# Embedding slots released one by one, with running sums per k-tile in a PSUM bank

## The chip, the cores and the metric

The kernel runs on one core of a Trainium2 chip. The metric is the device time of one execution in microseconds; a version is judged by the median of several executions.

## The reference

The reference is one forward pass of a recommender (a factorization machine beside a three-layer network) on a batch of 2048:

```python
fm_first  = sum(cat_t1[f, cat_feats[:, f]]) + sum(cont_t1 * cont_feats)
E = concat([cat_t2[f, cat_feats[:, f]],                # 26 gathered rows of 64
            cont_t2 * cont_feats[:, :, None]], axis=1)   # 13 rows of 64
s = sum(E, axis=1)
fm_second = 0.5 * sum(s * s - sum(E * E, axis=1), axis=1)
deep = E.reshape(2048, 39 * 64)
h = relu(batchnorm(deep @ W1 + b1, g1, be1))             # W1: 2496 x 1024
h = relu(batchnorm(h @ W2 + b2, g2, be2))                # W2: 1024 x 512
deep_out = (h @ W3 + b3)[:, 0]
out = sigmoid(bias + fm_first + fm_second + deep_out)    # returned as [1 - out, out]
```

The batch norms take mean and variance over the whole batch. The tables have 26 x 12500 rows.

## The kernel before

The batch is cut into 8 blocks of 256 rows, two tiles of 128 rows each (`BT`). The first seven blocks run in loops on every engine; the last is written out behind them. A block's 26 categorical features are taken as 13 k-tiles (`KT`) of two features. A table row holds 65 numbers, the embedding's 64 and the first-order weight, so a k-tile is 130 columns (`PAIR`) of the buffer `emb`, which exists once: two row tiles by 13 slots of 130 columns.

*GpSimd* fetches the rows: for each slot four indirect DMAs (two row tiles, two features), 52 a block, in the order of the k-tiles (L261). Its queue is strict: a wait in it holds all later gathers. The 13 slots stand in three groups, `GROUPS = [(0, 4), (4, 8), (8, 13)]`. Before a group's first gather of block b + 1, GpSimd waits until the group's indices are staged (`idx_ready`), until VectorE has summed the group in block b (`summed`) and until ScalarE has squared it (`squared`). Those three are what frees a group's slots.

*TensorE* transposes a slot as soon as it is gathered (`transpose`, L754: two transposes of 128 x 128 into the PSUM bank `tp[k % 3]`), and then multiplies the k-tile before it (`multiply_tiles`, L763: 12 matmuls with 512 columns; `xhi` and `xlo` are stationary, W1 streams). Each product is made of three, high by high, high by low and low by high, on float32 split in two parts. *ScalarE* copies the transposed tile out as the high part (`x_high`, L300, line of `xhi`) and waits for TensorE's transposes to do so; *VectorE* subtracts it from the PSUM tile (`x_low`, L516) to get `xlo`, and frees the bank. In the first seven blocks the embeddings are stationary, so the sums come out with batch rows on partitions; at the end of a block ScalarE copies the four sum banks out (`stage`), TensorE turns them (`turn`, L786) and ScalarE stores them (`sums_out`, L330). At a block's start four matmuls (`continuous_tiles`, L835) bring in the continuous features, whose part of W1 was folded beforehand. The last block has the weights stationary (`multiply`, L791) and needs no turning.

For the factorization machine ScalarE squares a group's slots with a running total per row (`square`, L314, into `esq`), two instructions per group, behind the group's last `x_high`; VectorE sums a group's slots (`group_sum`, L523, into `part`) and copies the group's next indices (`stage_indices`, L496), both behind the group's last `x_low`. At a block's end `fm_terms` adds up the three partial sums and combines them with the continuous features' part (`misc`, in PSUM bank 7, made by `misc_products`, L824). In the last block the third group is squared and summed later, behind the first part of the hidden layer.

Behind the blocks follow the second layer (L879, 4 column blocks of 512 batch rows), its batch norm, the last layer and the sigmoid.

Of the kernel before, what the change touches and what calls it, by code (L numbers as in the profile page):

```python
# [29 lines left out]
GROUPS = [(0, 4), (4, 8), (8, KT)]  # L30
# [15 lines left out]
FM_STEPS = 8  # L46
# [4 lines left out]
def build(nc, table, cat, cont_t, cont_tab, cont_diag, w1, w2, b1_row, params, out):  # L51
# [39 lines left out]
    part = place("part", [P, len(GROUPS), BT * PAIR], f32)  # L91
    junk = place("junk", [P, (KT - 8) * P], bf16, 2)
    misc_sb = place("misc_sb", [P, BT, ROW + 1], f32)
    tot = place("tot", [P, BT, PAIR], f32)
# [6 lines left out]
    esq = place("esq", [P, TILES, len(GROUPS)], f32)  # L101
# [42 lines left out]
    with ExitStack() as ctx:  # L144
# [7 lines left out]
        misc = bank[7][:, 0:BT * 128].rearrange("p (j c) -> p j c", j=BT)  # L152
# [10 lines left out]
        idx_ready = [sem(f"idx_ready{g}") for g in range(len(GROUPS))]  # L163
        gathered = [sem(f"gathered{k}") for k in range(KT)]
        group_open = sem("group_open")
# [10 lines left out]
        squared = [sem(f"squared{g}") for g in range(len(GROUPS))]  # L176
        summed = [sem(f"summed{g}") for g in range(len(GROUPS))]
# [60 lines left out]
        @block.gpsimd  # L238
        def _(pool):

            nc.gpsimd.iota(idx_off[:, :], pattern=[[VOCAB, CAT]], base=0,
                           channel_multiplier=0).then_inc(off_made, 1)
            nc.gpsimd.memset(ident[:, :], 1.0).then_inc(ident_zero, 1)
            pool.wait_ge(ident_zero, 1)
            nc.gpsimd.affine_select(out=ident[:, :], in_=ident[:, :], compare_op=ALU.is_equal, fill=0.0,
                                    base=0, pattern=[[-1, P]], channel_multiplier=1).then_inc(ident_made, 1)
            with pool.Fori(0, BLOCKS) as b:
                for g, (k0, k1) in enumerate(GROUPS):
                    pool.wait_ge(idx_ready[g], b + 1)


                    pool.wait_ge(summed[g], b + EMPTY)
                    pool.wait_ge(squared[g], BT * b + EMPTY)

                    pool.sem_inc(group_open, 1)
                    for k in range(k0, k1):
                        for j in range(BT):
                            for half in range(2):
                                at = k * PAIR + half * ROW
                                f = 2 * k + half  # L260
                                nc.gpsimd.indirect_dma_start(  # L261
                                    out=emb[:, j, at:at + ROW], out_offset=None, in_=table,
                                    in_offset=bass.IndirectOffsetOnAxis(ap=idx_now[:, j, f:f + 1], axis=0),
                                ).then_inc(gathered[k], 16)

        @block.scalar
        def _(act):
# [4 lines left out]
            for free in (*squared, *acc_free):  # L272
                act.sem_inc(free, EMPTY)
            act.wait_ge(ctab_in, 16)
# [27 lines left out]
            def square(b, g):  # L302

                k0, k1 = GROUPS[g]
                for j in range(BT):
                    rows = emb[:, j, :].rearrange("p (k c) -> p k c", c=PAIR)[:, k0:k1, 1:1 + P]

                    if j:
                        act.wait_ge(squared[g], BT * b + (j + EMPTY))
                    elif g:  # L310
                        act.wait_ge(squared[g - 1], BT * b + (BT + EMPTY))
                    else:
                        act.wait_ge(squared[-1], BT * b + EMPTY)
                    nc.scalar.activation(  # L314
                        junk[:, 0:(k1 - k0) * P].rearrange("p (k c) -> p k c", c=P), rows, ACT.Square,
                        accum_out=esq[:, ds(b * BT + j, 1), g]).then_inc(squared[g], 1)
# [40 lines left out]
            for g, (k0, k1) in enumerate(GROUPS):  # L357
                for k in range(k0, k1):
                    x_high(b, k)
                    if k in W2HI_AT:  # L360
                        act.wait_ge(w2_in, 16 * C1)
                        for i in W2HI_AT[k]:
                            nc.scalar.activation(w2hi[:, i, :], w2raw[:, i, :], ACT.Copy).then_inc(w2hi_ready, 1)
                if g < len(GROUPS) - 1:
                    square(b, g)
# [66 lines left out]
            square(b, len(GROUPS) - 1)  # L432
# [32 lines left out]
        def _(dve):  # L465
            for free in (*summed, *split_done, misc_read, fm_step):
                dve.sem_inc(free, EMPTY)
            nc.vector.memset(eps[:, :], EPS).then_inc(eps_ready, 1)
# [7 lines left out]

            def find_rows(t0, t1):
# [5 lines left out]
                w = emb[:, 1, GROUPS[1][0] * PAIR:][:, cols]  # L483
# [9 lines left out]
            def stage_indices(g, first_tile):  # L493
                k0, k1 = GROUPS[g]
                src = idx_all[:, :].rearrange("p (t f) -> p t f", f=CAT)
                nc.vector.tensor_copy(idx_now[:, :, 2 * k0:2 * k1],  # L496
                                      src[:, ds(first_tile, BT), 2 * k0:2 * k1]).then_inc(idx_ready[g], 1)
# [3 lines left out]
            stage_indices(0, 0)  # L501
            find_rows(BT, TILES)
            for g in range(1, len(GROUPS)):
                stage_indices(g, 0)
# [14 lines left out]
            def group_sum(b, g):  # L519

                k0, k1 = GROUPS[g]
                rows = emb[:, :, :].rearrange("p j (k c) -> p j c k", c=PAIR)[:, :, :, k0:k1]
                nc.vector.tensor_reduce(part[:, g, :].rearrange("p (j c) -> p j c", c=PAIR), rows,  # L523
                                        AX.X, ALU.add).then_inc(summed[g], 1)
# [5 lines left out]
            def fm_terms(b):  # L530
# [4 lines left out]
                for g in range(len(GROUPS)):  # L535
                    dve.wait_ge(summed[g], b + (1 + EMPTY))
                nc.vector.tensor_reduce(tot[:, :, :].rearrange("p j c -> p (j c)"),
                                        part[:, :, :].rearrange("p g c -> p c g"), AX.X,
                                        ALU.add).then_inc(fm_step, 1)
                done_steps(1)  # L540

                nc.vector.tensor_tensor(ssum[:, :, :], tot[:, :, 1:1 + DIM], tot[:, :, 1 + DIM:1 + P],
                                        ALU.add).then_inc(fm_step, 1)
                nc.vector.tensor_tensor(lin0[:, :], tot[:, :, 0], tot[:, :, PAIR - 1],
                                        ALU.add).then_inc(fm_step, 1)
                done_steps(3)
                dve.wait_ge(misc_read, b + (1 + EMPTY))
                nc.vector.tensor_tensor(ssum[:, :, :], ssum[:, :, :], misc_sb[:, :, 0:DIM],
                                        ALU.add).then_inc(fm_step, 1)
                nc.vector.tensor_tensor(lin1[:, :], lin0[:, :], misc_sb[:, :, DIM], ALU.add).then_inc(fm_step, 1)  # L550
                done_steps(5)
# [5 lines left out]
                done_steps(7)  # L557
# [9 lines left out]
            with dve.Fori(0, BLOCKS - 1) as b:  # L567
                for g, (k0, k1) in enumerate(GROUPS):
                    for k in range(k0, k1):
                        x_low(b, k)  # L570
# [400 lines left out]
```

## Time and profile before

| what | value |
|---|---|
| median of three runs | 871.6 us (862.63 to 871.77) |
| the profiled execution | 873.61 us, span 871.9 us |
| TensorE matmul, busy | 556.1 us, 64% of the span |
| TensorE weight load | 423.1 us, 49% |
| VectorE | 215.5 us, 25% |
| ScalarE | 214.6 us, 25% |
| GpSimd | 393.6 us, 45% |
| granted TensorE clock, mean | 0.795 of full speed |

The span runs from the first to the last instruction; the profiled execution's own time is a little longer. Busy shares are averages over the weight load and split at the start (the first 60 us or so), the eight blocks and the layers behind them (the last 100 us). GpSimd's busy time is the issuing of gathers, not their transfer. A row of a timeline gives start, duration, engine, line, output and inputs, and in brackets how long the engine stood idle before it and what ended that; "remote" stands where no instruction of the profile that had just ended explains the end of a wait. PE rows of matmuls have modelled ends.

### The profile page before, as it was taken

To read this page: it belongs to the slowest core of one execution; us is meant where nothing else is said; L and a number is where in the kernel's file an instruction comes from. 1 tells how busy PE (TensorE), PEld (TensorE's weight loads), DVE (VectorE), ACT (ScalarE), POOL (GpSimd) and SP (SyncE) were. 2 spreads that over 40 slices of the span, in tenths; PEclk is the share of its full clock that TensorE was granted. 3 is DMA by queue.
4 is the path that set the end of the run, shared out by engine and by line. 5 is a ranking of instruction groups with operands and counts; after the bars stand their busy time and mean duration, and the time that the engine had idled before them with its cause. 6 is when DMAs were issued, how large, how long until landed. Compare 5 with 4: busy or idle time off the path is not lost.

```text
span 871.9 us, 7168 instructions
## 1 busy us (share of the span) xinstructions
PE 556.1 (64%) x2325; PEld 423.1 (49%) x2325; DVE 215.5 (25%) x451; ACT 214.6 (25%) x429; POOL 393.6 (45%) x423
## 2 busy tenths in 40 slices
PE   2336728492576349562867756827592475889998
PEld 0014516271445236351636534615372365878887
DVE  2421103030222104110301130203120131366446
ACT  2641103020111003110301130202120121268865
POOL 6771762657173744376266555671747161000000
PEclk9757958696777758695869775967786787999999
DMA  9551330223021321123032322230313121200000
GB/s 306 125 125 9 24 25 6 26 16 27 6 26 12 27 16 15 16 24 25 5 26 19 21 18 22 20 27 4 28 15 27 9 23 13 92 2 1 1 1 1
DMA packets 18026, 26.78 MB, mean 31 GB/s; under 512 B 7603, under 2 KB 7835, under 8 KB 18012
## 3 DMA queue, kind: packets, MB, share of 16 engines
q0 software_dynamic: 13312, 13.87, 20.3%
q1 hardware_dynamic: 4384, 12.66, 4.3%
q8 instruction: 8, 0.13, 0.1%
q10 hardware_dynamic: 316, 0.07, 0.0%
q14 instruction: 6, 0.05, 0.0%
HBM read 26.56 MB, written 0.02 MB: 30 GB/s over the span
## 4 chain that ended last, share of the span: by engine, by line
PE 41%; another core or an unknown queue 39%; issue 10%; ACT 5%; DVE 2%; SPq 1%; DMA 1%; ACTq 0%; DVEq 0%
PE bank L763 24%; PE bank L879 8%; PE bank L791 4%; PE bank L754 2%; ACT h L330 1%; PE bank L835 1%; ACT h L443 1%; ACT xhi L300 1%; SPq L223 1%; DVE xlo L516 1%; DMA h<-in_w 1%; ACT junk L314 1%; PE bank L786 1%; DVE h L699 0%
## 5 line engine op out<-in xcount | busy, mean ns | idle before, releaser
L261 POOL DMA_INDIRECT emb<-in_table,idx_now x416 | 392.9, 944 | 330.1 <-DVE idx_now L496 204.5
L763 PE MATMUL bank<-w1hi,xhi 128*128 128x512 f32 x364 | 175.7, 483 | 238.0 <-issue 145.2
L763 PEld LDWEIGHTS bank<-w1hi,xhi 128*128 128x128 f32 x364 | 82.4, 226 | 260.4 <-issue 148.2
L300 ACT ACTIVATE xhi<-bank 128x256 fp32r<-128x256 f32 x104 | 38.8, 383 | 555.6 <-remote 372.6
L516 DVE TENSOR_TENSOR xlo<-bank,xhi 128x256 fp32r<-128x256 f32 x104 | 43.0, 422 | 521.2 <-ACT xhi L300 297.0
L763 PE MATMUL bank<-w1lo,xhi 128*128 128x512 f32 x364 | 164.4, 452 | 0.0
L763 PE MATMUL bank<-w1hi,xlo 128*128 128x512 f32 x364 | 162.6, 447 | 0.0
L763 PEld LDWEIGHTS bank<-w1hi,xlo 128*128 128x128 f32 x364 | 81.0, 223 | 21.2
L763 PEld LDWEIGHTS bank<-w1lo,xhi 128*128 128x128 f32 x364 | 82.8, 228 | 16.3
L754 PE MATMUL bank<-ident,emb 128*128 128x128 f32 x208 | 43.0, 290 | 18.4 <-issue 18.4
L523 DVE TENSOR_REDUCE part<-emb 128x260 f32<-128x1040 f32 (+1 forms) x24 | 52.9, 2205 | 0.0
L754 PEld LDWEIGHTS bank<-ident,emb 128*128 128x128 f32 x208 | 29.9, 151 | 42.9 <-issue 31.1
L879 PE MATMUL bank<-hhi,w2hi 128*128 128x512 f32 x128 | 49.9, 390 | 0.8 <-ACT hhi L385 0.8
L879 PE MATMUL bank<-hhi,w2lo 128*128 128x512 f32 x128 | 49.8, 389 | 0.0
L835 PE MATMUL bank<-m_sb,cont_sb 14*128 14x512 f32 x56 | 38.1, 808 | 11.6 <-ACT h L330 9.0
L791 PE MATMUL bank<-xhi,w1hi 128*128 128x256 f32 x104 | 31.7, 306 | 14.5 <-DVE xlo L516 11.3
L879 PE MATMUL bank<-hlo,w2hi 128*128 128x512 f32 x128 | 38.2, 390 | 0.0
L314 ACT ACTIVATE junk<-emb 128x512 bf16<-128x512 f32 (+1 forms) x48 | 31.9, 664 | 2.7
L791 PE MATMUL bank<-xlo,w1hi 128*128 128x256 f32 x104 | 29.9, 294 | 1.1 <-issue 1.1
L791 PE MATMUL bank<-xhi,w1lo 128*128 128x256 f32 x104 | 30.4, 294 | 0.1
L564 DVE BATCH_NORM_STATS2 stats<-h x56 | 20.0, 415 | 37.1 <-ACT h L330 24.1
L637 DVE TENSOR_TENSOR hlo<-hfull,hhi 128x512 fp32r<-128x512 f32 x32 | 22.0, 690 | 28.4 <-ACT hfull L393 28.3
(89 smaller groups left out, 483.2 us busy)
## 6 DMA issues: line engine op xcount, KB each, us to landing
h<-in_w SPq DMA_DIRECT2D x13, 512.0 KB
emb<-in_table,idx_now POOLq DMA_INDIRECT x416
h<-in_w SPq DMA_DIRECT2D x1, 3072.0 KB
w2raw<-in_w SPq DMA_DIRECT2D x8, 256.0 KB, 3.8
h<-in_w SPq DMA_DIRECT2D x1, 256.0 KB
idx_all<-in_cat SPq DMA_DIRECT2D x1, 208.0 KB, 2.6
cont_sb<-in_cont_t SPq DMA_DIRECT2D x8, 13.0 KB
diag<-in_cont_diag ACTq DMA_DIRECT2D x1, 45.5 KB, 2.8
```

The lines of the kernel that those rows point to most:

```text
L261: nc.gpsimd.indirect_dma_start(out=emb[:, j, at:at + ROW], out_offset=None, in_=table, in_offset=bass.IndirectOffsetOnAxis(ap=idx_now[:, j ...
L300: nc.scalar.activation(xhi[:, s, :], tp[k % TP], ACT.Copy).then_inc(xhi_ready, 1)
L314: nc.scalar.activation(junk[:, 0:(k1 - k0) * P].rearrange("p (k c) -> p k c", c=P), rows, ACT.Square, accum_out=esq[:, ds(b * BT + j, 1), ...
L516: nc.vector.tensor_tensor(xlo[:, s, :], tp[k % TP], xhi[:, s, :].bitcast(f32), ALU.subtract).then_inc(split_done[k % TP], 1)
L523: nc.vector.tensor_reduce(part[:, g, :].rearrange("p (j c) -> p j c", c=PAIR), rows, AX.X, ALU.add).then_inc(summed[g], 1)
L564: nc.vector.bn_stats(stats1[:, c, ds(b, 1), :].rearrange("p b s -> p (b s)"), h1[:, c, ds(b * BC, BC)]).then_inc(stats1_done, 1)
L637: nc.vector.tensor_tensor(hlo[:, k, :], hfull[:, i % 2, :], hhi[:, k, :].bitcast(f32), ALU.subtract).then_inc(h_split, 1)
L754: done = nc.tensor.transpose(tp[s][:, j * P:(j + 1) * P], emb[:, j, k * PAIR + 1:k * PAIR + 1 + P], ident[:, :])
L763: done = nc.tensor.matmul(bank[i][:, :], x[:, k % XT, cols], w[:, k, channels], start=False, stop=stop and n == 2, skip_group_check=True)
L791: return nc.tensor.matmul(acc[c], w[:, k, c * P:(c + 1) * P], x[:, k % XT, :], start=False, stop=stop, skip_group_check=True)
L835: done = nc.tensor.matmul(bank[i][:, :], cont_sb[:, j * P:(j + 1) * P], m_sb[:, half * HALF:(half + 1) * HALF], start=True, stop=False, sk ...
L879: done = nc.tensor.matmul(bank2(n, m), w[:, k, cols], x[:, k, :], start=(k == 0 and i == 0), stop=(k == C1 - 1 and i == 2))
```

## The change

Slots are released one at a time. GpSimd waits before each slot's four gathers instead of before each group; the three semaphores count over all slots and blocks. So that it can, the work that frees a slot is done per k-tile: ScalarE squares slot k right behind `x_high` of k (two instructions of 128 columns), VectorE adds slot k to a running sum right behind `x_low` of k and then copies the next indices of slot k. The running sum `tot` lies in PSUM, in bank 7, and `misc` moves to the free half of bank 4, which it shares with `tp[0]`; therefore TensorE makes `misc_products` before the transposes of slot 0 instead of behind them, and waits for `misc_read` at slot 3. In the last block slots 0 to 7 are added and squared early and the other five later, as before; their squares are single, and a copy of `tot` leaves PSUM before the second layer. The count of gathers, transposes and products is unchanged.

```diff
-GROUPS = [(0, 4), (4, 8), (8, KT)]
-FM_STEPS = 8
+FM_STEPS = 7
+ADDED_EARLY = 8
...
-        misc = bank[7][:, 0:BT * 128].rearrange("p (j c) -> p j c", j=BT)
+        misc = bank[ACC_BANKS][:, BC:BC + BT * 128].rearrange("p (j c) -> p j c", j=BT)
+        tot = bank[ACC_BANKS + TP][:, 0:BT * PAIR].rearrange("p (j c) -> p j c", j=BT)
...
             with pool.Fori(0, BLOCKS) as b:
-                for g, (k0, k1) in enumerate(GROUPS):
-                    pool.wait_ge(idx_ready[g], b + 1)
-                    pool.wait_ge(summed[g], b + EMPTY)
-                    pool.wait_ge(squared[g], BT * b + EMPTY)
-                    pool.sem_inc(group_open, 1)
-                    for k in range(k0, k1):
...
+                for k in range(KT):
+                    pool.wait_ge(idx_ready, b * KT + (k + 1))
+                    pool.wait_ge(summed, b * KT + (k + 1))
+                    pool.wait_ge(squared, b * (BT * KT) + BT * (k + 1))
+                    pool.sem_inc(slot_open, 1)
...
-            def square(b, g):
...
+            def square(b, k):
+
                 for j in range(BT):
...
+                    act.wait_ge(squared, (b + 1) * (BT * KT) + (BT * k + j))
+                    nc.scalar.activation(junk[:, :], emb[:, j, k * PAIR + 1:k * PAIR + 1 + P], ACT.Square,
+                                         accum_out=esq[:, ds(b * BT + j, 1), k]).then_inc(squared, 1)
...
-                for g, (k0, k1) in enumerate(GROUPS):
-                    for k in range(k0, k1):
-                        x_high(b, k)
-                    square(b, g)
+                for k in range(KT):
+                    x_high(b, k)
+                    square(b, k)
                 cont_squares(b + 1)
...
-            square(b, len(GROUPS) - 1)
+            for k in range(ADDED_EARLY, KT):
+                square(b, k)
...
-            def group_sum(b, g):
...
+            def add_up(b, k):
+
+                rows = emb[:, :, k * PAIR:(k + 1) * PAIR]
+                if k == 0:
+                    nc.vector.tensor_copy(tot, rows).then_inc(summed, 1)
+                else:
+                    dve.wait_ge(summed, (b + 1) * KT + k)
+                    nc.vector.tensor_tensor(tot, rows, tot, ALU.add).then_inc(summed, 1)
...
-                    group_sum(b, g)
-
-                    stage_indices(g, (b + 1) * BT)
-                fm_terms(b)
...
+                    add_up(b, k)
+                    stage_indices(k, (b + 1) * BT)
+                dve.wait_ge(summed, (b + 2) * KT)
+                fm_terms(b, tot)
...
             def transpose(b, k):
                 s = k % TP
+                if k == TP:
+                    pe.wait_ge(misc_read, b + (1 + EMPTY))
...
+            misc_products(0)
             transpose(0, 0)
-            misc_products(0)
...
                 multiply_tiles(b, KT - 1)
+                misc_products(b + 1)
                 transpose(b + 1, 0)
-                misc_products(b + 1)
                 for m in range(ACC_BANKS):
                     turn(b, m)
```

On GpSimd, in the loop over blocks: before, one wait opens four, four or five slots (rows are instructions, x15 is fifteen alike; `summed0` is the semaphore of group 0).

```order
L253 ISA [waits summed0,idx_ready0]
L261 DMA emb<-in_table,idx_now 128x65 [waits squared0]
L261 DMA emb<-in_table,idx_now 128x65 x15
L261 DMA emb<-in_table,idx_now 128x65 [waits squared1,idx_ready1,summed1]
L261 DMA emb<-in_table,idx_now 128x65 x15
L261 DMA emb<-in_table,idx_now 128x65 [waits squared2,idx_ready2,summed2]
L261 DMA emb<-in_table,idx_now 128x65 x19
```

The same place in the changed kernel, its first two slots:

```order
L251 ISA [waits summed,idx_ready]
L257 DMA emb<-in_table,idx_now 128x65 [waits squared]
L257 DMA emb<-in_table,idx_now 128x65 x3
L249 REGISTER_ALU
L251 REGISTER_ALU [waits summed,idx_ready]
L257 DMA emb<-in_table,idx_now 128x65 [waits squared]
L257 DMA emb<-in_table,idx_now 128x65 x3
```

The three waits now stand before every fourth gather; the gathers keep their order.

On VectorE, in the loop over blocks, at the end of the first group: before, the sum over four slots and the copy of their indices follow the fourth `xlo`.

```order
L516 TENSOR_TENSOR xlo<-bank,xhi 128x256 [waits xhi_ready]
L523 TENSOR_REDUCE part<-emb 128x260
L496 ISA
L496 COPY idx_now<-idx_all 128x2x8
L515 REGISTER_ALU
```

In the changed kernel, for the second slot (`bank` is `tot` in PSUM):

```order
L506 TENSOR_TENSOR xlo<-bank,xhi 128x256 [waits xhi_ready]
L515 ISA
L516 TENSOR_TENSOR bank<-emb,bank 128x260 [waits summed]
L485 ISA
L485 COPY idx_now<-idx_all 128x2x2
L505 REGISTER_ALU
```

The sum and the index copy have moved behind each `xlo`, in pieces of one slot.

## Rows read from the trace of the kernel before

**Rows 1.** Chain of waits, whole run: who waited for whom, us, times, longest.

```profile
ACT xhi L300 <- remote: 372.6, 30, 20.2
...
POOL emb L261 <- DVE idx_now L496: 204.5, 16, 18.8
```

**Rows 2.** Timeline of GpSimd: start, us, instruction, and idle time before it.

```profile
88.31 0.94 POOL L261 DMA_INDIRECT emb<-in_table,idx_now  x1 [17.89 <-DVE idx_now L496]
...
127.00 0.94 POOL L261 DMA_INDIRECT emb<-in_table,idx_now  x1 [0.30 <-issue]
...
146.73 0.94 POOL L261 DMA_INDIRECT emb<-in_table,idx_now  x1 [18.79 <-DVE idx_now L496]
...
641.52 0.94 POOL L261 DMA_INDIRECT emb<-in_table,idx_now  x1 [9.37 <-DVE idx_now L496]
...
723.56 0.94 POOL L261 DMA_INDIRECT emb<-in_table,idx_now  x1 [0.30 <-issue]
```

**Rows 3.** By stage, block 0: length; PE, PEld, DVE, ACT, POOL busy (x); clock granted; DMA.

```profile
88.00:99.00 11.00, 11.00 (x52) 8.85 (x51) 1.74 (x5) 1.66 (x5) 8.25 (x9) 1.00 0.28 23
99.00:133.00 34.00, 8.35 (x32) 6.25 (x30) 2.43 (x3) 1.22 (x5) 21.93 (x24) 0.68 0.35 24
```

**Rows 4.** Timeline of ScalarE and TensorE, blocks 0 and 1, columns as rows 2.

```profile
78.09 0.66 ACT L300 ACTIVATE xhi<-bank 128x256 fp32r<-128x256 f32 x2 [19.56 <-remote]
...
93.13 0.38 PE L754 MATMUL bank<-ident,emb 128*128 128x128 f32 x2
...
93.55 0.39 ACT L300 ACTIVATE xhi<-bank 128x256 fp32r<-128x256 f32 x1 [2.63 <-issue]
...
96.14 0.38 PE L754 MATMUL bank<-ident,emb 128*128 128x128 f32 x2
...
98.11 0.38 ACT L300 ACTIVATE xhi<-bank 128x256 fp32r<-128x256 f32 x1 [4.18 <-remote]
...
117.17 0.38 ACT L300 ACTIVATE xhi<-bank 128x256 fp32r<-128x256 f32 x1 [17.22 <-remote]
...
133.27 0.66 ACT L300 ACTIVATE xhi<-bank 128x256 fp32r<-128x256 f32 x2 [15.71 <-remote]
...
139.00 0.38 PE L754 MATMUL bank<-ident,emb 128*128 128x128 f32 x2
```

**Rows 5.** Timeline of GpSimd, ScalarE and TensorE around a short pause.

```profile
481.14 0.94 POOL L261 DMA_INDIRECT emb<-in_table,idx_now  x1 [0.30 <-issue]
...
485.29 0.36 ACT L300 ACTIVATE xhi<-bank 128x256 fp32r<-128x256 f32 x1
...
487.23 0.94 POOL L261 DMA_INDIRECT emb<-in_table,idx_now  x1 [5.14 <-DVE idx_now L496]
...
493.32 0.38 ACT L300 ACTIVATE xhi<-bank 128x256 fp32r<-128x256 f32 x1 [2.65 <-issue]
...
495.91 0.38 PE L754 MATMUL bank<-ident,emb 128*128 128x128 f32 x2
...
499.18 0.38 ACT L300 ACTIVATE xhi<-bank 128x256 fp32r<-128x256 f32 x1 [5.48 <-remote]
```

**Rows 6.** The page's costliest groups: busy us, mean ns, idle before.

```profile
L516 DVE TENSOR_TENSOR xlo<-bank,xhi 128x256 fp32r<-128x256 f32 x104 | 43.0, 422 | 521.2 <-ACT xhi L300 297.0
...
L314 ACT ACTIVATE junk<-emb 128x512 bf16<-128x512 f32 (+1 forms) x48 | 31.9, 664 | 2.7
```

**Rows 7.** Timeline of TensorE at the turn into the last block.

```profile
700.98 0.38 PE L754 MATMUL bank<-ident,emb 128*128 128x128 f32 x2
...
708.84 0.69 PE L754 MATMUL bank<-ident,emb 128*128 128x128 f32 x2
...
728.90 0.58 PE L791 MATMUL bank<-xhi,w1hi 128*128 128x256 f32 x1 [7.54 <-DVE xlo L516]
```

**Rows 8.** Timeline of VectorE and GpSimd beside a group's sum.

```profile
98.87 2.05 DVE L523 TENSOR_REDUCE part<-emb 128x260 f32<-128x1040 f32 x1
...
99.54 0.94 POOL L261 DMA_INDIRECT emb<-in_table,idx_now  x1 [0.30 <-issue]
```

More of the change, by code:

```diff
@@ L162, in build @@
         idx_step = sem("idx_step")
-        idx_ready = [sem(f"idx_ready{g}") for g in range(len(GROUPS))]
+        idx_ready = sem("idx_ready")
         gathered = [sem(f"gathered{k}") for k in range(KT)]
-        group_open = sem("group_open")
+        slot_open = sem("slot_open")
         m_done, m_ready = sem("m_done"), sem("m_ready")
@@ L175, in build @@
         acc_free = [sem(f"acc_free{m}") for m in range(ACC_BANKS)]
-        squared = [sem(f"squared{g}") for g in range(len(GROUPS))]
-        summed = [sem(f"summed{g}") for g in range(len(GROUPS))]
+        squared, summed = sem("squared"), sem("summed")
         misc_full, misc_read = sem("misc_full"), sem("misc_read")
@@ L271, in _ @@
             act.dma_start(m_sb[CONT:CROWS, :], b1_row).then_inc(b1_in, 16)
-            for free in (*squared, *acc_free):
+            for free in acc_free:
                 act.sem_inc(free, EMPTY)
+            act.sem_inc(squared, BT * KT)
             act.wait_ge(ctab_in, 16)
@@ L356, in _ @@
             b = BLOCKS - 1
[L357 to L365, printed above, removed]
+            for k in range(KT):
+                x_high(b, k)
+                if k < ADDED_EARLY:
+                    square(b, k)
+                if k in W2HI_AT:
+                    act.wait_ge(w2_in, 16 * C1)
+                    for i in W2HI_AT[k]:
+                        nc.scalar.activation(w2hi[:, i, :], w2raw[:, i, :], ACT.Copy).then_inc(w2hi_ready, 1)
             act.wait_ge(eps_ready, 1)
@@ L465, in _ @@
         def _(dve):
-            for free in (*summed, *split_done, misc_read, fm_step):
+            for free in (*split_done, misc_read, fm_step):
                 dve.sem_inc(free, EMPTY)
+            dve.sem_inc(summed, KT)
             nc.vector.memset(eps[:, :], EPS).then_inc(eps_ready, 1)
@@ L672, in _ @@
             nc.vector.memset(ones[:, :], 1.0).then_inc(ones_ready, 1)
-            group_sum(b, len(GROUPS) - 1)
-            fm_terms(b)
+            rows = emb[:, :, :].rearrange("p j (k c) -> p j c k", c=PAIR)[:, :, :, ADDED_EARLY:KT]
+            chained(nc.vector.tensor_reduce(last_add[:, :, :], rows, AX.X, ALU.add))
+            chained(nc.vector.tensor_tensor(last_tot[:, :, :], last_tot[:, :, :], last_add[:, :, :], ALU.add))
+            fm_terms(b, last_tot)
             dve.wait_ge(fm_step, FM_STEPS * BLOCKS + EMPTY)
-            for g in range(len(GROUPS)):
-                dve.wait_ge(squared[g], BT * BLOCKS + EMPTY)
+            dve.wait_ge(squared, (BLOCKS + 1) * BT * KT)
             chained(nc.vector.tensor_reduce(esq_sum[:, :], esq[:, :, :], AX.X, ALU.add))
@@ L883, in products @@
                 return done
+            pe.wait_ge(summed, BLOCKS * KT + ADDED_EARLY + 1)
             for n in range(N2 - 1):
```

122 lines of the change are left out of this document (52 added, 70 removed).

## The prediction

> **What bounds the kernel now.** I read the waits first: of everything that an engine waits for, ScalarE's wait for the copy `xhi` is the largest (372.6 us in 30 waits, its releaser not seen), and GpSimd waits 204.5 us for indices, in 16 [rows 1]. Then GpSimd's timeline. It issues the gathers in bursts, 52 per block of 256 rows, one every 1.25 us inside a burst ((127.00 - 88.31) / 31), which is 64.9 us a block. The first gather of block 1 starts at 88.31 and that of block 7 at 641.52, so a block lasts 92.2 us, and GpSimd pauses for 27.3 us of it [rows 2]. Neither TensorE nor GpSimd is full. The table by stage says why: in the first 11 us of a burst TensorE ran 52 matmuls, in the next 34 us, most of the burst left, only 32, and the clock granted fell from 1.00 to 0.68 of full speed [rows 3]. TensorE is held up while gathers are being issued.
>
> The timeline gives that hold its size. The transposes at 93.13 reach ScalarE at 93.55, in time. The next ones, at 96.14, reach it only at 98.11; by then the burst is 7.8 us old. After that ScalarE gets one transposed tile in 19 us and is free again only at 133.27, 5.3 us after the burst ended (127.00 + 0.94) [rows 2, 4]. So **a burst is free for TensorE during its first 5 to 8 us, then nearly stops it until it is over**. Slots of the embedding buffer are released by TensorE's progress, so GpSimd then runs dry. A block is 64.9 us of gathers plus the pauses, and the change must be judged by how it alters the pauses.
>
> **The change part by part.** *Release by slot.* Before, a burst of 16 or 20 gathers opens when a whole group has been transposed, split, squared and summed; now four gathers open with each k-tile. The pause after a burst has two parts. First the late work of TensorE has to come through: 5.3 us after 32 gathers [rows 2, 4] and 3.2 us after 16 (482.08 to 485.29) [rows 5]. Then the slot has to be released: from ScalarE's last copy at 485.29 to the next burst at 487.23 are 1.9 us [rows 5]. In the changed kernel that chain is one copy, two squares of 128 columns (0.66 us is the mean of the long ones, so some 0.5 us each as an estimate [rows 6]), one addition and one copy of indices: I take 2.4 us, 1.9 at the least, and 2.9 with one square more on it. A pause thus costs 3.0 + 2.4 = 5.4 us after a burst of four slots, and about 4.9 after three.
>
> How many slots come per burst follows from the timeline after 133.27, which has no gathers until 146.73. Two tiles come through at once (the x2 of that row), the third is transposed at 139.00, 5.7 us later, and the fourth 3.0 us after that, by the pace of 93.13 to 96.14 [rows 4]. The new burst starts 2.4 us after the release and hurts from 5 to 8 us on, thus 7.6 to 10.2 us after the release. The third slot is safe and the fourth is on the border. Three slots per cycle are 15.0 + 4.9 = 19.9 us, 6.6 per slot; four are 20.0 + 5.4 = 25.4, 6.35 per slot. For 13 slots that is 82.6 to 86.2 us. The turn from block to block releases nothing while TensorE does the continuous part and turns the sums (700.98 to 708.84, 7.9 us [rows 7]); the slots in hand cover it in part, and I add 2 us, 0 at the least and 5.4, a whole pause, at the most. A block is then 82.6 to 91.6 us. I take **86.5**, the middle of the cycles and the 2 us, against 92.2 before.
>
> *Start.* Block 0's second and third tile reach ScalarE together at 78.09, after a wait of 19.56 us [rows 4]. From there the first slot is released, so block 1's gathers start at 78.1 + 2.4 = 80.5 and not at 88.31. The products of the continuous part, now ahead of the first transposes, push these into the same held stretch; I take it that two slots still come at 78.1.
>
> *End.* Before, the last gather ends at 724.5 and the kernel runs 147.4 us more; TensorE takes up the second tile of the last block at 728.90, and 143.0 us remain [rows 2, 7]. With slots released singly, GpSimd finishes when TensorE stands at the turn into the last block: 7.9 us to its second transposes [rows 7], 4.4 us for the first tile (between the pace of 3.0 and the 5.7 after a stall, above), then the 143.0: 155.3. This takes back 8 us of the gain.
>
> *VectorE and ScalarE.* Thirteen additions of 260 columns replace two reductions of 2.05 us and one of five tiles; the nearest row, `xlo` of 256 columns out of PSUM, is 0.42 us [rows 6], so 5.5 us a block in place of more. Ten more index copies come beside them. ScalarE makes 26 short squares for 6 long ones: 13 us for some 5. Both engines have this time free under TensorE's 3.0 us per tile: copy and squares are 1.4 us. Where two tiles come at once the second copy waits 1.0 us, under the multiplication of the first; if that cover failed it would be 4 times 1.0 us a block, 28 us in all. The waits that are new hold little: an addition waits for the one before it, with the index copy and the next `xlo` queued behind; a square for the square before it, with the next `xhi` behind; GpSimd at each slot, with only gathers behind; TensorE at its fourth transposes for a copy that VectorE makes beside the first tile. All are done a tile earlier. The squares put off behind the hidden layer grow by some 3 us on ScalarE, under TensorE's long multiplication; zero to 3 us.
>
> Beside a sum on VectorE the trace shows gathers undisturbed: the reduction at 98.87 lasted 2.05 us, and the gather issued inside it follows its forerunner by the usual 1.25 us (0.94 busy, 0.30 idle) [rows 8]. The Trainium skill (SBUF — State Buffer, SBUF: two separate sides) warns that a VectorE copy from SBUF to SBUF can lock GpSimd out while it writes descriptors. Ten more copies of some 0.2 us (an estimate from the 0.42 us of `xlo`) in seven blocks would by that rule add up to 14 us. The row speaks against it, and the sum holds none of it.
>
> *The sum.* Span = 80.5 + 7 x T - 6 (the pause, with some of the turn, that the last burst has no more behind it) + 155.3 = 229.8 + 7T, and T = 86.5 gives 835.3. The profiled execution took 1.7 us beyond its span, and 2.0 us more than the median of 871.6, so 835 stands against that median. In the same terms the kernel comes out even at T = 91.7, at 26.8 us of pauses per block.
>
> **The rivals.** *R1, the hold is not tied to the gathers.* Then single slots let GpSimd run on, a block is the 64.9 us of gathers plus at most the turn (7.9), and the time is 685 to 740. The Trainium skill's rule that engine ports and DMA ports of SBUF are apart and neither slows the other (same page and section) would have it so. Against it: the late copies set in 5 to 8 us into a burst and stop 3 to 5 us after its end [rows 2, 4, 5]. Chance 0.07.
>
> *R2, a milder hold.* If GpSimd stays behind TensorE by one slot, the bursts may be so broken up that TensorE is hardly held: T of 75 to 83, 755 to 811 us. For it: a pause of 5.1 us before 487.23 was enough for the next tiles to be in time, at 493.32 [rows 5]. Against it: TensorE needs 3.0 us a tile and the gathers 5.0, so they catch up to a steady burst. Chance 0.12.
>
> *R3, nothing gained.* The late tiles arrive in lumps, so slots do too, and the turn costs a whole pause: T of 90 to 93, 860 to 881 us. Chance 0.14.
>
> *R4, slower.* The short pause does not clear the hold, each burst hurts from its start, and only the two slots that come through at its end are released per cycle. That is 6.5 pauses of 5.4 us, 35 us a block, T = 100, 930 us; it decides from the fifth full pause on (27 us). The row at 495.91, first late at 499.18, 8.7 us into a burst that followed a short pause, speaks against it: that is as late as after a long one [rows 5]. But none of the rows shows a pause under 5 us. Chance 0.15.
>
> **How the numbers follow.** My forecast, T from 83 to 90 with three or four slots per burst, gives 811 to 860 us and has 0.52: predicted 835. The range takes it with R3, the better half of R2 and R4's beginning: 765 to 890; R1, what is left of R2 and most of R4 stay out. What a measurement of this kernel can tell from no change is about 1%, below 863 or above 880. Forecast, R1 and R2 lie below (0.71, a little of it lost at the edge), R3 mostly between, R4 above: 0.69 faster, 0.15 the same, 0.16 slower.
>
> **What the changed profile would show.** GpSimd's rows: first gather of block 1 near 80, blocks of 83 to 90 us, about four pauses of 5 us per block in place of two of 10 and 19, and bursts of 12 to 16 gathers. ScalarE's waits for `xhi` without a seen releaser: more of them, none near 20 us, fewer in total than 372.6 us. The last stretch after the gathers is longer by 8 us. I am wrong if GpSimd issues without pauses (R1), if the waits for `xhi` add up to as much as before in shorter pieces (R3), or if the bursts hold two slots (R4).

## The result and the profile after

The changed kernel takes **825.8 us** (median of 10, 824.8 to 829.1) against 874.4 for the kernel before (median of 10, 862.6 to 878.8), run on the same chip: a ratio of 0.948, 95% interval 0.945 to 0.952. The profiled execution took 826.8 us, its span is 825.1.

GpSimd's timeline after, for block 1 and the ends of the loop (of the rows that continue a burst, with 0.3 us ahead of them, only the last of the first burst and the last of all stand here; columns as [rows 2]):

```profile
80.22 0.94 POOL L257 DMA_INDIRECT emb<-in_table,idx_now  x1 [9.84 <-ACT junk L303]
...
98.98 0.94 POOL L257 DMA_INDIRECT emb<-in_table,idx_now  x1 [0.31 <-issue]
104.95 0.95 POOL L257 DMA_INDIRECT emb<-in_table,idx_now  x1 [5.03 <-ACT junk L303]
...
129.06 0.95 POOL L257 DMA_INDIRECT emb<-in_table,idx_now  x1 [4.38 <-ACT junk L303]
...
153.85 0.97 POOL L257 DMA_INDIRECT emb<-in_table,idx_now  x1 [5.10 <-DVE idx_now L485]
...
165.30 0.95 POOL L257 DMA_INDIRECT emb<-in_table,idx_now  x1 [6.72 <-DVE idx_now L485]
...
592.94 0.95 POOL L257 DMA_INDIRECT emb<-in_table,idx_now  x1 [6.34 <-DVE idx_now L485]
...
671.13 0.94 POOL L257 DMA_INDIRECT emb<-in_table,idx_now  x1 [0.30 <-issue]
```

Where [rows 2] has bursts of 32 and 20 with pauses of 18.8 and some 10 us, there are now 16, 16, 16 and 4 gathers with pauses of 4 to 5 us and one over 6 at the turn (the change from one block to the next). A block lasts (592.94 - 80.22) / 6 = 85.5 us; before it was 92.2.

One cycle after, on ScalarE, TensorE and VectorE, answers to [rows 4]:

```profile
84.02 0.38 ACT L297 ACTIVATE xhi<-bank 128x256 fp32r<-128x256 f32 x1 [3.34 <-issue]
...
90.08 0.38 ACT L297 ACTIVATE xhi<-bank 128x256 fp32r<-128x256 f32 x1 [4.85 <-PE bank L743]
...
93.88 0.38 PE L743 MATMUL bank<-ident,emb 128*128 128x128 f32 x2
...
102.82 0.38 ACT L297 ACTIVATE xhi<-bank 128x256 fp32r<-128x256 f32 x1 [11.54 <-remote]
...
103.91 0.16 DVE L485 COPY idx_now<-idx_all 128x4 int32 x1
103.92 0.36 ACT L297 ACTIVATE xhi<-bank 128x256 fp32r<-128x256 f32 x1
```

Two tiles reach ScalarE while the burst runs (84.02, 90.08), the next only at 102.82, 2.9 us after the last gather ended (98.98 + 0.94), and the fourth 1.1 us later. From 102.82 to the next gather are 2.1 us; the last release in it, the index copy, ends at 104.07, and GpSimd's gather starts 0.88 us after that. The waits after, as [rows 1]:

```profile
ACT xhi L297 <- remote: 316.0, 39, 12.9
...
POOL emb L257 <- DVE idx_now L485: 79.6, 19, 6.7
POOL emb L257 <- ACT junk L303: 77.7, 15, 9.8
```

ScalarE's waits for `xhi` without a seen releaser are more (39 for 30), shorter (12.9 at most for 20.2) and less in total (316.0 for 372.6). GpSimd waits 157.3 us for slots in place of 204.5. The new work costs what it was priced at, from the page of after: two instructions of 0.31 and 0.19 us for a square, 0.42 for an addition.

```profile
L303 ACT ACTIVATE junk<-emb 128x128 bf16<-128x128 f32 x208 | 63.9, 307 | 12.0
...
L303 ACT ACTIVATION_READ_ACCUMULATOR junk<-emb (+1 forms) x208 | 39.6, 191 | 0.0
...
L516 DVE TENSOR_TENSOR bank<-emb,bank 128x260 f32<-128x260 f32 x91 | 38.5, 423 | 0.0
```

By stage, burst and pause (columns as [rows 3]): 55 matmuls in a burst of 19 us and three in the pause; [rows 3] has 52 in the first 11 us of its burst and 32 in the next 34.

```profile
80.00:99.00 19.00, 13.30 (x55) 10.23 (x53) 2.41 (x9) 2.71 (x14) 14.20 (x16) 0.86 0.33 25
99.00:105.00 6.00, 1.29 (x3) 1.10 (x4) 1.51 (x6) 1.94 (x10) 0.97 (x2) 0.50 0.16 11
```

TensorE at the turn into the last block, after, answers to [rows 7]:

```profile
671.78 0.44 PE L743 MATMUL bank<-ident,emb 128*128 128x128 f32 x2
...
678.32 0.69 PE L743 MATMUL bank<-ident,emb 128*128 128x128 f32 x2
...
683.89 0.37 PE L780 MATMUL bank<-xhi,w1hi 128*128 128x256 f32 x1
```

The last gather ends at 672.1 as the turn begins. 6.2 us later stand the second transposes, 5.6 after those the products of the second tile, and 141.2 remain.

| term of the sum, us | predicted | measured |
|---|---|---|
| first gather of block 1 | 80.5 | 80.2 |
| block T | 86.5 | 85.5 |
| last block's gathers | T - 6 = 80.5 | 79.1 |
| from the last gather to the end | 155.3 | 153.0 |
| span | 835.3 | 825.1 |

### The profile page after: what moved, and what is told of

Read it like the earlier page. It is cut to its first block, busy times and chain, and to the rows that moved or that the text cites. A ratio compares the mean times of both kernels' runs of the same rounds, so it can differ in the third digit from the quotient of the medians.

```text
span 825.1 us, 8440 instructions
## 1 busy us (share of the span) xinstructions
PE 566.1 (69%) x2325; PEld 430.5 (52%) x2325; DVE 199.8 (24%) x601; ACT 251.1 (30%) x749; POOL 394.6 (48%) x423
## 4 chain that ended last, share of the span: by engine, by line
PE 43%; another core or an unknown queue 35%; issue 11%; ACT 6%; DVE 3%; DMA 2%; ACTq 1%; SPq 0%; DVEq 0%
PE bank L752 18%; PE bank L868 9%; PE bank L780 5%; PE bank L824 4%; ACT junk L303 3%; PE bank L743 3%; DMA h<-in_w 2%; PE bank L726 2%; PE bank L775 1%; ACT xhi L297 1%; DVE xlo L506 1%; ACT h L430 1%; PE bank L813 1%; PE bank L833 1%
## 5 line engine op out<-in xcount | busy, mean ns | idle before, releaser
L752 PE MATMUL bank<-w1hi,xhi 128*128 128x512 f32 x364 | 181.6, 499 | 196.5 <-DVE xlo L506 178.2
L297 ACT ACTIVATE xhi<-bank 128x256 fp32r<-128x256 f32 x104 | 39.9, 384 | 470.1 <-remote 316.0
L752 PE MATMUL bank<-w1lo,xhi 128*128 128x512 f32 x364 | 169.0, 464 | 0.0
L752 PE MATMUL bank<-w1hi,xlo 128*128 128x512 f32 x364 | 167.5, 460 | 0.0
L752 PEld LDWEIGHTS bank<-w1hi,xlo 128*128 128x128 f32 x364 | 83.9, 230 | 22.5
L752 PEld LDWEIGHTS bank<-w1lo,xhi 128*128 128x128 f32 x364 | 85.5, 235 | 16.8
L303 ACT ACTIVATE junk<-emb 128x128 bf16<-128x128 f32 x208 | 63.9, 307 | 12.0
L303 ACT ACTIVATION_READ_ACCUMULATOR junk<-emb (+1 forms) x208 | 39.6, 191 | 0.0
L516 DVE TENSOR_TENSOR bank<-emb,bank 128x260 f32<-128x260 f32 x91 | 38.5, 423 | 0.0
L813 PE MATMUL bank<-ctab,cont_sb 13*128 13x65 f32 x32 | 7.2, 307 | 37.7 <-issue 37.7
L824 PE MATMUL bank<-m_sb,cont_sb 14*128 14x512 f32 x56 | 31.9, 715 | 0.0
```

What stands on the lines that cost most here:

```text
L297: nc.scalar.activation(xhi[:, s, :], tp[k % TP], ACT.Copy).then_inc(xhi_ready, 1)
L303: nc.scalar.activation(junk[:, :], emb[:, j, k * PAIR + 1:k * PAIR + 1 + P], ACT.Square, accum_out=esq[:, ds(b * BT + j, 1), k]).then_inc( ...
L516: nc.vector.tensor_tensor(tot, rows, tot, ALU.add).then_inc(summed, 1)
L752: done = nc.tensor.matmul(bank[i][:, :], x[:, k % XT, cols], w[:, k, channels], start=False, stop=stop and n == 2, skip_group_check=True)
L813: nc.tensor.matmul(misc[:, j, 0:ROW], cont_sb[0:CONT, cols], ctab[:, :], start=True, stop=True)
L824: done = nc.tensor.matmul(bank[i][:, :], cont_sb[:, j * P:(j + 1) * P], m_sb[:, half * HALF:(half + 1) * HALF], start=True, stop=False, sk ...
```

## The experiments

The comparisons ran on several chips, and the kernel before differs between them (last section), so each time stands beside that of the kernel before on the same chip ("before there").

**By group again.** One part undone:

```diff
                 for k in range(KT):
-                    pool.wait_ge(idx_ready, b * KT + (k + 1))
+                    if k in (0, 4, 8):
+                        last = {0: 4, 4: 8, 8: KT}[k]
+                        pool.wait_ge(idx_ready, b * KT + last)
...
```

> The changed kernel with one thing undone: GpSimd again waits before slots 0, 4 and 8 for the whole group; sums, squares and index copies stay per slot. Theory (what counts is how the release cuts the gathers into bursts): bursts of 32 and 20 gathers come back with pauses near 18 and 10 us, the first gather of block 1 goes back to about 87, a block lasts 91 to 93 us, and the time is 860 to 878 us. Rival (the gain comes from the cheaper sums and shorter squares, or from the moved products): the time stays at 820 to 835.

872.1 us (median of 4: three at 869.3 to 875.8, one at 850.5; before there 900.6). The GpSimd timeline of the longest, one block:

```profile
185.46 0.94 POOL L259 DMA_INDIRECT emb<-in_table,idx_now  x1 [16.52 <-DVE idx_now L487]
...
210.39 0.94 POOL L259 DMA_INDIRECT emb<-in_table,idx_now  x1 [5.24 <-ACT junk L305]
...
236.30 0.96 POOL L259 DMA_INDIRECT emb<-in_table,idx_now  x1 [6.26 <-DVE idx_now L487]
```

In this run the block is back at 92.1 us. The next experiment, which keeps the release by slot, takes 826.4 us on the same chip: waiting by group again costs 46 us, or 24 against the one run at 850.5. So the release by slot gains 24 to 46 of the 74 us between 900.6 and 826.4. Where the rest comes from, the cheaper sums and squares or something else, is not shown, as the kernel before has no trace on this chip. The bursts are not those expected: 16, 16 and 20, with 16 us of pause at the turn. The same 27 us of pauses stand in other places, and block 1 starts at 93.1, not at 87.

**The running sum in SBUF.** `last_tot` is a buffer in SBUF:

```diff
-        tot = bank[ACC_BANKS + TP][:, 0:BT * PAIR].rearrange("p (j c) -> p j c", j=BT)
+        tot = last_tot[:, :, :]
```

> The changed kernel with the running sum in SBUF in place of PSUM. Theory (VectorE's sums do not touch the gathers, wherever they lie): gathers stay 1.25 us apart in a burst, a block stays at 85.5 us, 822 to 830 us. Rival (a VectorE addition with both ends in SBUF locks GpSimd out): 13 additions of some 0.4 us hold the gathers up by about 5.5 us a block, gaps between gathers over 1.5 us beside each sum, 850 to 865 us.

826.4 us (before there 900.6; ratio 0.919, interval 0.915 to 0.923). A sum inside a burst, on VectorE and GpSimd:

```profile
214.76 0.95 POOL L257 DMA_INDIRECT emb<-in_table,idx_now  x1 [0.30 <-issue]
215.19 0.42 DVE L516 TENSOR_TENSOR last_tot<-emb,last_tot 128x260 f32<-128x260 f32 x1
215.53 0.17 DVE L485 COPY idx_now<-idx_all 128x4 int32 x1
216.01 0.94 POOL L257 DMA_INDIRECT emb<-in_table,idx_now  x1 [0.30 <-issue]
```

The gather behind the sum comes after the usual 1.25 us. The lock of the Trainium skill (SBUF — State Buffer, SBUF: two separate sides), which the prediction weighed for copies from SBUF to SBUF, does not show here: the index copy at 215.53 is such a copy, and the gather at 216.01 keeps its 1.25 us beside it too. ([Rows 8], which the prediction set against the lock, shows a reduction and no copy.) And the PSUM bank is not where the gain is from.

**No gathers after block 0.** PE waits for `slot_open` in place of the data:

```diff
-                            nc.gpsimd.indirect_dma_start(
...
-                pe.wait_ge(gathered[k], 16 * 2 * BT * (b + 1))
+                pe.wait_ge(gathered[k], 16 * 2 * BT)
+                pe.wait_ge(slot_open, b * KT + (k + 1))
```

> Leaves out all gathers after block 0; the later blocks work on block 0's rows, and slots are opened in the same order. Theory (TensorE is held only while gathers are issued): blocks of 13 x 3.0 + 8 = 47 us, no wait of ScalarE for xhi with an unseen releaser over 5 us after 80 us, about 555 us in all. Rival (TensorE's own pace or its granted clock sets the block): blocks over 65 us, 680 us or more.

557.7 us in one execution (before there 900.6). The table by stage of that run (columns as [rows 3]), and ScalarE's continuous squares, one per block:

```profile
80.00:400.00 320.00, 320.00 (x1449) 248.76 (x1448) 100.97 (x371) 124.90 (x505) 0.00 (x0) 0.97 0.00 0
```

```profile
115.82 0.40 ACT L334 ACTIVATE cont_sq<-cont_sb 13x256 f32<-13x256 f32 x1
...
209.16 0.40 ACT L334 ACTIVATE cont_sq<-cont_sb 13x256 f32<-13x256 f32 x1
```

Two blocks take 93.3 us, 46.7 each, TensorE is busy without a gap at a granted clock of 0.97, and the one wait for `xhi` without a seen releaser lies at 78.4, behind block 0's gathers. Gathers hold TensorE; its own pace is 46.7 us a block.

**Short rows.** From block 1 on:

```diff
-                                out=emb[:, j, at:at + ROW], out_offset=None, in_=table,
+                                out=emb[:, j, at:at + 13], out_offset=None,
+                                in_=table.rearrange("r (q c) -> (r q) c", c=13),
```

> Leaves out four fifths of what the gathers carry: from block 1 on, each of the 128 rows of a gather brings 13 numbers (of other rows of the table) in place of 65; the count of gathers stays. Theory (TensorE is held by the gathers being issued, not by the bytes that they move): bursts and pauses as before, blocks of 83 to 87 us, 815 to 835 us. Rival (the bytes written into SBUF hold it): pauses fall away, blocks of 65 to 73 us, 680 to 740 us.

830.1 us in one execution (before there 899.4), blocks of 85.8 us with pauses as before, 5.4 us in this one:

```profile
363.27 0.94 POOL L270 DMA_INDIRECT emb<-in_table,idx_now  x1 [5.38 <-ACT junk L317]
```

A fifth of the bytes holds TensorE as much, so it is not the bytes. The number of gathers, their rows and their cadence stayed; which of these counts was not separated. The Trainium skill (SBUF — State Buffer, SBUF: two separate sides) has engines and transfers on ports of their own. That the bytes do not matter agrees; the gain that the prediction's R1 drew from it, TensorE undisturbed, does not come.

**One product of three, in the kernel before.**

```diff
-                for n, (w, x) in enumerate(((w1hi, xhi), (w1lo, xhi), (w1hi, xlo))):
+                for n, (w, x) in enumerate(((w1hi, xhi),)):
...
```

> The kernel before; leaves out two of the three products of every tile in the seven blocks (high by low and low by high), so that a tile is 6 matmuls in place of 14. Measures the hold in the long bursts. Theory A (while gathers are issued TensorE's instructions come through at a fixed rate: 19.1 us for the 14 matmuls and 14 weight loads of a tile, 0.68 us each): late copies xhi follow one another in a burst after 12 x 0.68 = 8.2 us. Theory B (the hold is a time, whatever is in the queue): 17 to 20 us as before. Under A four or five tiles come through in a burst of 32 in place of two, and a block is shorter by 5 us or more; under B by at most 3.

Late copies in the first burst of that run:

```profile
91.59 0.38 ACT L300 ACTIVATE xhi<-bank 128x256 fp32r<-128x256 f32 x1 [1.16 <-PE bank L754]
...
98.71 0.38 ACT L300 ACTIVATE xhi<-bank 128x256 fp32r<-128x256 f32 x1 [6.73 <-remote]
...
107.14 0.38 ACT L300 ACTIVATE xhi<-bank 128x256 fp32r<-128x256 f32 x1 [8.05 <-remote]
...
120.60 0.38 ACT L300 ACTIVATE xhi<-bank 128x256 fp32r<-128x256 f32 x1 [13.08 <-remote]
```

In each of the seven bursts the last three steps from copy to copy take 4.2 to 7.1, then 5.0 to 9.2, then 9.2 to 14.2 us, where [rows 4] has one of 19 (98.11 to 117.17). B is out, as none takes 17 us. A's 8.2 us is near the mean of these 21 steps (8.0), but the last one is always the slowest, so a fixed rate is not shown. So many tiles came through that the groups opened in time: unbroken bursts of 52, one pause of 25 us, 851.5 us in one execution (before there 899.4). A block of 89.4 us is only 2.8 less than the 92.2 before, where A expected 5 or more.

**Squares, sum and indices ahead.** `square(b, k)` moves ahead of `x_high(b, k)`, `add_up` and `stage_indices` ahead of `x_low`, each behind a wait for `gathered[k]`:

```diff
                 for k in range(KT):
+                    pool.wait_ge(transposed, b * KT + (k + 1))
...
+                    square(b, k)
                     x_high(b, k)
-                    square(b, k)
```

> The changed kernel with the squares, the sum and the index copy of a slot made as soon as the slot is gathered, ahead of xhi and xlo; GpSimd waits for the slot's transposes as well. Only TensorE's word is then left in the release. Theory (a pause is 2.9 us until TensorE's late work comes through plus 2.1 us of copies, squares and sum): the second part goes, pauses fall from 4.8 to about 3.2 us, a block lasts 76 to 79 us with three or four slots per burst, 755 to 785 us. Rival (a shorter pause is paid by an earlier hold, two or three slots per burst): blocks of 82 to 88 us, 800 to 840 us. Second rival (the squares ahead delay the copies xhi): slower than 826.

807.6 us (before there 900.6; ratio 0.897, interval 0.894 to 0.901), blocks of 82.9 us. GpSimd, and the copy ahead of its first row:

```profile
559.48 0.38 ACT L298 ACTIVATE xhi<-bank 128x256 fp32r<-128x256 f32 x1 [7.41 <-remote]
...
560.33 0.94 POOL L258 DMA_INDIRECT emb<-in_table,idx_now  x1 [3.92 <-ACT junk L305]
...
576.84 0.94 POOL L258 DMA_INDIRECT emb<-in_table,idx_now  x1 [6.83 <-DVE idx_now L487]
```

A full pause falls by 1.1 us only, from 5.0 to 3.9, since GpSimd's start stays: 0.85 us from the copy at 559.48, which waits for the same transposes as this slot does. (The square named in the row belongs to the next slot.) The turn still costs 6.8 us, in two blocks 10.2. The time is in the rival's range, but for its reason only in part: 22 of the 39 bursts behind block 0 still hold three or four slots, the others one or two.

**Transposes two slots ahead**, on top of that:

```diff
-                for k in range(1, KT):
+                for k in range(2, KT):
                     transpose(b, k)
-                    multiply_tiles(b, k - 1)
+                    multiply_tiles(b, k - 2)
...
```

> The kernel with the squares, sum and index copy ahead (807.6 us), and TensorE's transposes two slots ahead of the products in place of one. Theory (a hold stops TensorE as soon as it needs a word back, so one tile more in the queue is one slot more per cycle): bursts of 16 to 20 gathers, one pause less in two blocks, blocks of 79 to 81 us, 785 to 800 us. Rival (the slots per cycle are set by the time until the hold begins, not by the queue): 803 to 812 us.

811.0 us (808.9 to 813.3; before there 899.4; 0.901, 0.897 to 0.906). Three copies now come at the burst's end (186.03, 187.13, 188.22), but the next one at 194.03 is already late:

```profile
186.03 0.38 ACT L298 ACTIVATE xhi<-bank 128x256 fp32r<-128x256 f32 x1 [8.84 <-remote]
187.13 0.36 ACT L298 ACTIVATE xhi<-bank 128x256 fp32r<-128x256 f32 x1
188.22 0.36 ACT L298 ACTIVATE xhi<-bank 128x256 fp32r<-128x256 f32 x1
194.03 0.39 ACT L298 ACTIVATE xhi<-bank 128x256 fp32r<-128x256 f32 x1 [4.64 <-remote]
```

Mostly four slots per cycle again, and blocks of 83.2 us: the rival had it.

**The turn.** On the kernel with the work ahead, slot 0 of the next block is squared and added before the turn's copies and statistics.

```diff
                 cont_squares(b + 1)
+                square(b + 1, 0)
                 for i in range(ACC_BANKS):
...
                 fm_terms(b, tot)
+                add_up(b + 1, 0)
+                stage_indices(0, (b + 2) * BT)
```

> The kernel with the squares, sum and index copy ahead (807.6 us), and at the turn from block to block those of the next block's slot 0 also ahead of the turn's copies and statistics. Theory (the pause at the turn, 6.5 to 9.9 us, waits for ScalarE and VectorE, which are busy with the turn): it falls to the 3.8 us of the other pauses, blocks of 77 to 80 us, 770 to 790 us. Rival (the pause at the turn is TensorE's own, or moves to slot 1): 800 to 812 us.

793.5 us (789.3 to 797.4; before there 899.4; 0.882, 0.877 to 0.888), blocks of 79.6 us: the blocks as the theory had them, the time 3.5 us above its range. The pause at the turn is 2.1 to 3.7 us now, but another of 1.3 to 4.9 us follows before slot 1: in part it has moved there, as the rival said.

**A stop of GpSimd after every slot**, in the changed kernel, which computes all that the reference does:

```diff
                             ).then_inc(gathered[k], 16)
+                    nc.gpsimd.memset(stop[:, :], 0.0).then_inc(stopped, 1)
+                    pool.wait_ge(stopped, b * KT + (k + 1))
```

> The changed kernel with a stop of GpSimd after every slot: it fills a scratch of 512 columns and waits for that, which with the start of the next gather should be 1.2 to 1.5 us after each four gathers (worked out from 0.20 us for 128 columns and 0.87 us from the last release to the next gather in the changed kernel's trace). Theory (the hold is a backlog that grows with the burst, 2.9 us after 16 gathers and 5.3 after 32, and is worked off in any stop): 1.3 us after 5 us of gathers clear it, no tile comes late by more than 2 us, blocks of 82 to 86 us, 800 to 830 us. Rival (late work comes through only after nearly 3 us without a gather): the pauses of 4.8 us stay and the stops are added, blocks of 94 to 99 us, 885 to 925 us.

**771.0 us** in one execution, without an interval (before there 866.4, median of 7, 853.6 to 882.8). GpSimd and the waits of that run:

```profile
154.04 0.94 POOL L259 DMA_INDIRECT emb<-in_table,idx_now  x1 [0.30 <-issue]
154.97 0.55 POOL L263 MEMSET stop<- 128x512 f32 x1
156.54 0.95 POOL L259 DMA_INDIRECT emb<-in_table,idx_now  x1 [1.03 <-issue]
...
662.67 0.94 POOL L259 DMA_INDIRECT emb<-in_table,idx_now  x1 [0.30 <-issue]
...
666.53 0.38 ACT L301 ACTIVATE xhi<-bank 128x256 fp32r<-128x256 f32 x1 [5.00 <-PE bank L747]
```

```profile
ACT xhi L301 <- PE bank L747: 407.3, 88, 6.3
...
POOL emb L259 <- DVE idx_now L489: 9.2, 6, 4.0
```

A stop makes the step from gather to gather 2.51 us in place of 1.25. With it no wait for `xhi` without a seen releaser is left, and GpSimd waits 9.2 us for slots in the whole run. A block is 82.4 us (13 stops), within what was expected. The time is 29 us below the 800 that was the least expected, because of the end: at the last gather, 662.67, TensorE has only its last tile left (`xhi` at 666.53), and 105.6 us remain where the changed kernel has 153.0. Against the span of the changed kernel the start loses 7.4 us, six blocks gain 18.4, the last block's gathers lose 2.6, and the end gains 47.4: TensorE no longer enters the tail with a block's work in hand.

**A stop after every second slot.**

```diff
                             ).then_inc(gathered[k], 16)
+                    if k % 2 == 0:
+                        nc.gpsimd.memset(stop[:, :], 0.0).then_inc(stopped, 1)
+                        pool.wait_ge(stopped, b * 7 + (k // 2 + 1))
```

> The changed kernel with the stop of 1.26 us after every second slot only (slots 0, 2, ... 12: seven per block in place of 13). Theory (a tile is late only from 5 to 8 us into a burst, and what is held after 10 us of gathers comes through within a stop): GpSimd never waits for a slot, a block is 65.0 + 7 x 1.26 = 73.8 us, and with eight blocks 8 x 8.6 us less than the 771 with a stop after each slot: 695 to 715 us. Rival (bursts of eight gathers already hold tiles over a stop, so that slots come late): pauses over 2 us in most blocks, blocks of 77 to 84 us, 735 to 800 us.

823.8 us (817.8 to 826.6; before there 899.6; 0.917, 0.913 to 0.921), blocks of 84.4 us. GpSimd beside a stop, a late copy ahead of it, and ScalarE's waits in the whole run:

```profile
455.55 0.54 POOL L264 MEMSET stop<- 128x512 f32 x1
459.60 0.95 POOL L259 DMA_INDIRECT emb<-in_table,idx_now  x1 [3.50 <-ACT junk L308]
```

```profile
457.46 0.38 ACT L302 ACTIVATE xhi<-bank 128x256 fp32r<-128x256 f32 x1 [7.53 <-remote]
```

```profile
ACT xhi L302 <- remote: 247.2, 37, 10.8
```

The theory fell: after 10 us of gathers the hold is there, 1.26 us do not clear it (247.2 us of waits, for none with a stop after every slot), and the gain is gone. Of the 10.6 us by which a block exceeds the expected 73.8, some 7 stand at the turn, where GpSimd pauses for 6.7 to 10.1 us; with a stop after every slot that pause is 1.4 us at most. The rival named the mechanism and was still 24 us too low.

**The products behind the transposes again**, on the kernel with the sum in SBUF:

```diff
+        misc = bank[7][:, 0:BT * 128].rearrange("p (j c) -> p j c", j=BT)
...
+                transpose(b + 1, 0)
                 misc_products(b + 1)
-                transpose(b + 1, 0)
```

> The changed kernel with one part undone: the products of the continuous part stand behind the transposes of slot 0 again, with misc in bank 7; the running sum lies in SBUF for that (826.4 us by itself). Theory (the four short products cost nothing where TensorE is not what GpSimd waits for): 822 to 832 us. Rival (ahead of the transposes at the turn they put the first slot off by their 0.7 us in each block): 818 to 822 us with them behind.

827.1 us (825.3 to 834.8; before there 866.4; 0.961, 0.945 to 0.978). The order of the continuous part is worth nothing that shows.

**The kernel before once more.**

> The kernel before, unchanged, for its trace on this chip, where it takes 897 to 905 us, and not 862 to 879. Theory (the same pauses in another pattern: its groups open sooner or later by a few us, and bursts run together or break up): blocks of 95 to 98 us, gathers 1.25 us apart and tiles of 3.0 us as before, but unbroken bursts of 52 with one long pause, or longer pauses after 32. Rival (a slower chip): gathers or TensorE's tiles take 3% longer each.

This came to a chip where it takes 866.4: 863.2 us in one execution, blocks of 90.5 us, bursts of 32 and 20 as in [rows 2]. It says nothing of the 900.

## Why the prediction was right, by its steps

*The bound.* A hold of TensorE by the gathers was read from late copies; leaving the gathers out showed it (46.7 us a block), and short rows that bytes are not the cause.

*Release by slot.* The forecast's mechanism, bursts of 12 to 16 with short pauses, is what happened, but for a burst of 4 before each turn. Sizes: a pause is 2.9 + 2.1 = 5.0 us, predicted 5.4, and 0.3 of it I had counted twice, as the last gather's cadence. A full cycle holds four slots nearly each time, where I took the middle of three and four. By these the 13 slots would take 13 x (20.0 + 4.7) / 4 = 80.3 us, 4.2 less than the 84.5 that I had. The **turn** was the term mis-sized the other way: 85.5 - 80.3 = 5.2 us, predicted 2.0 with 5.4 at the most. The turn cuts the last cycle to one slot, so a block pays four pauses in place of 3.25 (3.5 us), and its own pause is over a microsecond longer than the others. That pause ends with VectorE's index copy, which stands behind the statistics (the wait at 165.30); with slot 0 ahead of them it fell. T came within 1.0 us because the two misses cancel, and that closeness is luck; the 1.0 over seven blocks, with 2.3 us less at the end, 0.3 at the start and 0.3 in the last pause, is the 10 us of the span.

*Start and end.* The start was right to 0.3 us. The end takes back 5.6 us of the gain (153.0 for 147.4), predicted 8.

*VectorE and ScalarE.* Squares at 0.50 and additions at 0.42 us were priced right, and gathers beside sums keep their 1.25 us, in PSUM or SBUF.

*The rivals.* R1's and R4's blocks (65 to 73, 100) and R3's did not come. R2 said that broken bursts might leave TensorE almost unheld. They do, but not through a slot-wise release: GpSimd catches up and joins the slots to bursts of 16, as the prediction argued against it. A stop after each slot forces what R2 described, and gives 771.

*What stays open.* Why issuing gathers holds TensorE. I took it that its work is done and only the news comes late, as for the transposes at 93.88 and their copy at 102.82. That is not all: in the last block of the kernel before, which is written out, TensorE's products of one tile, with no wait between them, start late themselves while gathers are issued:

```profile
717.46 0.37 PE L791 MATMUL bank<-xhi,w1hi 128*128 128x256 f32 x1 [2.40 <-issue]
```

So the supply of TensorE's instructions may be held too; no run separates the two. The delay falls with fewer instructions of TensorE per tile, does not depend on the bytes, and needs more than 5 us of gathers without a stop. Whether the filling of the scratch matters, or the stop alone, was not tried, nor shorter stops, nor stops in the kernel with the work ahead.

## What to carry to other kernels

Before the release of buffers is made finer, look at what the released engine does to the one that releases: here GpSimd's gathers delay TensorE's work or the news of it, and the pattern of gathers and pauses sets the block. Splitting a wait gains what the shorter bursts free; measure the cycle (slots per burst, the time until held work comes through, release, start), and price the turn of the loop as a pause of its own. A deliberate short stop on the engine that is nominally the bound can be worth more than feeding it sooner (771.0 us, in one execution, where the work ahead has 793.5 at the best, on another chip), above all by the debt that the other engine no longer carries into the tail.

## What the runs showed of the hardware

A GpSimd stop of 1.26 us after every four gathers (5.0 us) left no wait for `xhi` without a seen releaser; the same stop after every eight left 247.2 us of them, of the 316.0 without stops. After its last release a gather starts 0.88 us later (104.07 to 104.95), and a shorter chain ahead does not shorten that (0.85 us, 559.48 to 560.33). The kernel before has medians of 866.4 to 900.6 us between the chips of these runs, while the changed kernel and its two near copies stayed at 825.8 to 827.1. So what the change gains depends on the chip: a ratio of 0.948 in the result, 0.919 for the copy with its sum in SBUF. A gather's mean is 0.94 to 0.95 us in the traces of both kernels, but no trace of the kernel before was taken where it needs 900 us, so the cause is not known.
